# FFN of a transformer block by Strassen's seven products, with values turned by DMA in the attention

## The chip, the cores and the metric

The kernel runs on the 8 cores of one Trainium2 chip. Each core works on 2048 of the 16384 tokens and nothing is exchanged. The time is device microseconds of the slowest core, as the median of several executions.

## The reference

```python
xn = layernorm(x)                                  # x: 16384 x 2048, fp32
q, k, v = xn @ wq.T, xn @ wk.T, xn @ wv.T          # 16 heads of 128; q and k with rope
scores = einsum('bshd,bstd->bsht', q, k) / sqrt(128)       # head against head, of one token
attn = einsum('bsht,bstd->bshd', softmax(scores), v) @ wo.T
w_scale = max(mean(abs(wf)), 1e-6)
w_quant = clip(round(wf / w_scale), -1, 1)
a_scale = max(abs(xn), axis=-1)
x_quant = clip(round(xn * 127 / a_scale), -127, 127)
ffn = (x_quant @ w_quant.T) * w_scale * a_scale / 127
out = x + attn + ffn
```

The attention is over the 16 heads of one token. Rope turns all heads of a token alike, so the scores don't change by it and the kernel leaves it out. All five weights are 2048 x 2048.

## The kernel before

A core's 2048 tokens are two halves h = 0 and 1 of 1024. There are ten stages in a fixed order (STAGES): projections to Q, K and V (SQ, SK, SV) of half 0, the same of half 1, then the output projection (SO) and the FFN (SF) of half 0, and SO and SF of half 1. A stage has 32 groups: 16 blocks of 128 output features (ob), each for two tiles of 512 tokens (t). A group is 16 matmuls of 128x128 by 128x512 in one bank of mm (function project, L433). Four banks take turns, so a group waits for the eviction of the fourth group before it. A block of weights is a unit of W (five buffers). GpSimd's queue loads and casts the weights of the projections (w_load, L875), SP's queue the FFN's from the internal tensor wfq (f_load, L315).

The attention of half 0 runs beside the groups of (1, SQ) and that of half 1 beside (0, SO), in 32 steps of 32 tokens. Ahead of group s, TensorE computes the scores of batch s+2 (L458), turns the weights (L474) and the values (L477) of batch s into the bank tr, and mixes batch s-1 (L487). VectorE takes the negated row maxima (row_max, L632), copies the turned pair from tr (turned, L648) and inverts the sums (row_scale, L641). ScalarE takes four exponents with their sums (exponent, L817), copies the mix (mixed, L826), writes the mask into a bank of scores (mask_bank, L803), and evicts every other group of SQ, SK and SV (L794, L797). GpSimd scales the weights (norm, L889).

The FFN's weights wf come in 32 pieces of 128x1024, twice. First VectorE sums absolute values (abs_sum, L582) at the groups of SUM_AT: ten late in (0, SV) and 22 in the first attention. One fp32 matmul at WS_AT and weight_scale (L591 to L596) give the scale. Then quant_weight (L605, L608) makes ternary bf16 pieces at QUANT_AT, from the end of (1, SQ) on, and SP stores them to wfq. For the second FFN operand GpSimd subtracts the mean from a residual tile (centre_residual, L903), VectorE quantises it in three operations (quantise_tile, L660 to L665), beside SO; one buffer takes the tile in half 0, two in half 1.

In an FFN group ffn_out scales the bank with wsc and the row S on VectorE (L677), add_y adds it to the residual tile on GpSimd (L909) and SP stores the result. Every engine's program is one list written by hand; nothing but semaphores sets the time of a step. SP's queue does its loads and stores in the order written.

## Time and profile before

| | us |
|---|---|
| median of three timed runs (1208.91 to 1209.68) | 1209.02 |
| profiled execution | 1210.91 |
| its span, on the slowest core | 1209.4 |
| spans of the eight cores | 1205.8 to 1209.4 |
| TensorE busy | 1180.7 (98%) |
| VectorE busy | 561.3 (46%) |
| ScalarE busy | 286.5 (24%) |
| GpSimd busy | 350.0 (29%) |

The profile is of one execution. Busy times of TensorE contain the overlap of matmuls in its pipeline, so the distance between starts is what counts, and the chain of waits, which follows the work that ended last back to the start. Idle time of another engine costs nothing so long as TensorE does not wait for it.

### The profile page before, as it was taken

How to read it: one execution, taken by the hardware profiler on the slowest of the kernel's cores; microseconds unless marked ns; L12 is line 12 of the kernel's file. 1: busy time of each engine (PE TensorE's matmuls, PEld its weight loads, DVE VectorE, ACT ScalarE, POOL GpSimd, SP SyncE). 2: the span in 40 equal slices, each digit the busy share in tenths (PEclk: the TensorE clock that was granted, in tenths of full speed). 3: DMA queues.
4: the chain of work that ended last, by engine and by line, in shares of the span. 5: the costliest groups of instructions: out<-in, count | busy, mean ns of one | idle time of the engine just before them, and what ended most of it. 6: DMA issues, size and time to landing. Idle time of an engine off the chain costs nothing.

```text
span 1209.4 us, 18598 instructions; the slowest of 8 cores (1205.8 to 1209.4 us)
## 1 busy us (share of the span) xinstructions
PE 1180.7 (98%) x6300; PEld 569.3 (47%) x6300; DVE 561.3 (46%) x857; ACT 286.5 (24%) x810; POOL 350.0 (29%) x358
## 2 busy tenths in 40 slices
PE   4899999999999999999999999999999999999998
PEld 2444444444445555544444445555544444444443
DVE  5468512222436665743433306878722248773221
ACT  5655300000005666500000005555300000000000
POOL 0010012322323232211111104555433354432333
PEclk9999999999999999999999999999999999999999
DMA  9499556567986887799899764555366695443442
GB/s 256 115 210 246 115 103 128 115 120 157 178 198 155 189 182 153 182 208 193 197 181 205 152 132 93 126 110 137 112 176 226 210 222 86 84 124 128 158 149 79
DMA packets 64123, 190.15 MB, mean 157 GB/s; under 512 B 7584, under 2 KB 7712, under 8 KB 61984
## 3 DMA queue, kind: packets, MB, share of 16 engines
q0 software_dynamic: 18432, 67.12, 34.9%
q1 hardware_dynamic: 45600, 121.85, 32.7%
q8 instruction: 53, 0.87, 0.3%
q14 instruction: 38, 0.31, 0.1%
HBM read 230.85 MB, written 25.20 MB: 212 GB/s over the span
## 4 chain that ended last, share of the span: by engine, by line
PE 95%; DMA 3%; SPq 0%; DVE 0%; issue 0%; POOLq 0%; DVEq 0%
PE mm L433 91%; DMA KV<-x 3%; PE av L487 1%; PE tr L474 1%; PE tr L477 1%; PE sc L458 1%; DMA W<-wq 1%; SPq L269 0%; DVE KV L624 0%; POOLq L937 0%; PE sc L405 0%; DVE G L677 0%; PE sc L452 0%; SPq L338 0%; SPq L337 0%
## 5 line engine op out<-in xcount | busy, mean ns | idle before, releaser
L433 PE MATMUL mm<-R,W 128*128 128x512 bf16 x5120 | 1119.0, 379 | 3.2 <-DMA W<-wq 2.8
L433 PEld LDWEIGHTS mm<-R,W 128*128 128x128 bf16 x5120 | 498.1, 98 | 591.6 <-issue 6.3
L624 DVE CAST KV<-mm 128x512 bf16<-128x512 f32 x64 | 44.3, 692 | 256.9 <-PE mm L433 256.9
L797 ACT ACTIVATE KV<-mm 128x512 bf16<-128x512 f32 x64 | 38.2, 597 | 384.3 <-PE mm L433 384.3
L677 DVE SCALAR_TENSOR_TENSOR G<-mm,wsc,S 128x512 f32<-128x512 f32 x64 | 48.0, 751 | 171.1 <-PE mm L433 171.1
L817 ACT ACTIVATE G<-sc,nmax 128x128 bf16<-128x128 f32 x256 | 90.7, 366 | 110.2 <-DVE nmax L632 100.5
L889 POOL TENSOR_TENSOR G<-G,rsum 128x512 bf16<-128x512 bf16 x64 | 66.3, 1037 | 154.0 <-DVE rsum L641 154.0
L909 POOL TENSOR_TENSOR KV<-KV,G 128x512 f32<-128x512 f32 x60 | 76.0, 1267 | 119.9 <-DVE G L677 119.6
L903 POOL TENSOR_TENSOR G<-KV,BA 128x512 f32<-128x512 f32 x60 | 75.6, 1268 | 25.7 <-DMA KV<-xr 17.8
L875 POOL DMA_DIRECT2D W<-wv x32 | 24.4, 762 | 171.7 <-PE mm L433 167.9
L660 DVE TENSOR_TENSOR G<-G,BB 128x512 f32<-128x512 f32 x64 | 58.7, 918 | 25.1 <-POOL G L903 24.4
L875 POOL DMA_DIRECT2D W<-wk x32 | 22.0, 688 | 165.3 <-PE mm L433 165.1
L632 DVE TENSOR_REDUCE nmax<-sc 128x4 f32<-128x512 f32 x64 | 44.1, 689 | 33.2 <-PE sc L458 33.0
L875 POOL DMA_DIRECT2D W<-wq x32 | 18.0, 564 | 131.7 <-PE mm L433 93.9
L817 ACT ACTIVATION_READ_ACCUMULATOR G<-sc,nmax 128x1 f32 x256 | 52.0, 203 | 0.0
L575 DVE TENSOR_TENSOR R<-G,BB 128x512 bf16<-128x512 f32 x32 | 25.5, 805 | 46.6 <-POOL G L882 46.6
L648 DVE COPY G<-tr 128x1024 bf16<-128x1024 bf16 x64 | 43.6, 682 | 1.2 <-PE tr L477 1.1
L529 DVE BATCH_NORM_STATS2 stats<-KV 128x6 f32<-128x512 f32 x64 | 39.9, 679 | 8.5 <-DMA KV<-x 8.4
L826 ACT ACTIVATE R<-av 128x512 bf16<-128x512 f32 x64 | 38.9, 608 | 12.9 <-PE av L487 12.8
L882 POOL TENSOR_TENSOR G<-G,BA 128x512 f32<-128x512 f32 x32 | 40.6, 1275 | 0.6
L685 DVE TENSOR_TENSOR KV<-mm,KV 128x512 f32<-128x512 f32 x60 | 40.4, 674 | 0.2 <-issue 0.2
L875 POOL DMA_DIRECT2D W<-wo x32 | 18.6, 581 | 72.4 <-PE mm L433 65.3
(65 smaller groups left out, 582.4 us busy)
## 6 DMA issues: line engine op xcount, KB each, us to landing
G<-wf SPq DMA_DIRECT2D x37, 512.0 KB, 6.9
KV<-x SPq DMA_DIRECT2D x16, 1024.0 KB, 11.6
W<-wq POOLq DMA_DIRECT2D x32, 512.0 KB, 7.6
W<-wk POOLq DMA_DIRECT2D x32, 512.0 KB, 6.8
W<-wv POOLq DMA_DIRECT2D x32, 512.0 KB, 7.1
W<-wo POOLq DMA_DIRECT2D x32, 512.0 KB, 5.2
W<-wfq SPq DMA_DIRECT2D x32, 512.0 KB, 3.7
KV<-xr SPq DMA_DIRECT2D x60, 256.0 KB, 3.3
```

The source lines that it names most:

```text
L433: m = e.matmul(mm[n % 4][:], W[u % NW][:, c * 128:(c + 1) * 128], mov, start=(c == 0), stop=(c == KC - 1))
L624: e.tensor_copy(qk_out(h, stg_, ob, t), bank_view(n, stg_)).then_inc(v_ev, 1)
L632: e.tensor_reduce(nmax[:, n % 4, :], sc[b % 2][:].rearrange("p (j c) -> p j c", c=128), axis=AX.X, op=ALU.max, negate=True).then_inc(v_mx, 1)
L648: e.tensor_copy(ATV[b % 2], tr[:]).then_inc(v_tr, 1)
L660: e.tensor_tensor(buf, buf, BB[:, t * 512:(t + 1) * 512], ALU.mult).then_inc(v_dq, 1)
L677: e.scalar_tensor_tensor(tb[s % 2], mm[n % 4][:], wsc[:, 0:1], S[:, (s % 2) * 512:(s % 2 + 1) * 512], ALU.mult, ALU.mult).then_inc(v_ev, 1)
L817: m = e.activation(Abuf[b % 3][:, j * 128:(j + 1) * 128], sc[b % 2][:, j * 128:(j + 1) * 128], AF.Exp, bias=nmax[:, n % 4, j:j + 1], accum ...
L875: e.dma_start(out=W[u % NW][:], in_=w_in[stg_][u % NOB]).then_inc(d_w[u % NW], 16)
L882: e.tensor_tensor(xt[i % 2], xt[i % 2], BA[:, i // 16 * 512:i // 16 * 512 + 512], ALU.add).then_inc(g_xn, 1)
L889: e.tensor_tensor(A, A, rsum[:, n % 4, :].unsqueeze(2).to_broadcast([128, 4, 128]), ALU.mult).then_inc(g_norm, 1)
L903: e.tensor_tensor(tb[s % 2 if h else 0], y_tile(s), BA[:, (s % 2) * 512:(s % 2 + 1) * 512], ALU.add).then_inc(g_d, 1)
L909: e.tensor_tensor(y_tile(s), y_tile(s), tb[s % 2], ALU.add).then_inc(g_y, 1)
```

## The change

**The FFN.** For each half, features in and out and tokens are cut in two (x11, x12, x21, x22: first index the half of the 16 input chunks, second the tile of 512 tokens). The eight block products of a pair of output blocks (b, b+8) become seven, each of eight matmuls: m2 and m5 take blocks of x as they are, m4 x21-x11, m3 x12-x22, m1 X1 = x11+x22, m6 X6 = x12-x22+X1, m7 X7 = x21-x11+X1. They accumulate in two banks A and B per b, and m1 has its own; six former banks of attention and projection serve three b at a time. ScalarE keeps m2 (keep_m2), VectorE makes m2+m5-m1 (fb), and A and B are each read out twice: after m4 and m3 as they are, after m7 and m6 with fb added. SEQ is the order: products 2, 5, 4, 3 of b = 0, 1, 2 first, the rest of these, then 2, 5, 1, 4, 3, 7, 6 of each b.

**The token sums** are made on VectorE (sum_tokens) and GpSimd (sum_tokens_3, sum_tokens_7) beside the first products of the half.

**The factors of the weights** are seven per b and are stored in the order of SEQ. Quantised pieces come in fours (quad, in BB and S), and GpSimd makes five sums of them (factors). A load of W holds two factors, so a unit lasts two products of eight matmuls. Absolute sums are moved to the first K and V stages (SUM_AT), quantising to the groups from (1, SQ) + 1 on (QUANT_AT).

**The attention.** ScalarE issues a transposing DMA per batch (turn_values), from the values in KV to VT, two buffers. TensorE turns the weights only, VectorE copies 512 columns.

**Half 0's quantisation** has two buffers (tq). The row of scales is loaded into S after the last quantised tile, since S holds pieces and a buffer before.

```diff
+SEQ = [(b, m) for m in (2, 5, 4, 3) for b in range(3)]
+SEQ += [(0, 1), (1, 1), (0, 6), (1, 6), (0, 7), (1, 7), (2, 1), (2, 6), (2, 7)]
+SEQ += [(b, m) for b in range(3, 8) for m in (2, 5, 1, 4, 3, 7, 6)]
+Y_AT = {4: lambda b: 2 * (b + 8), 3: lambda b: 2 * b + 1, 7: lambda b: 2 * b,
+        6: lambda b: 2 * (b + 8) + 1}
+Y_ORDER = [Y_AT[m](b) for b, m in SEQ if m in Y_AT]
...
-SUM_AT = [INDEX[0, SV, 6 + p, 0] for p in range(10)]
-SUM_AT += [first(1, SQ) + s for s in range(22)]
-WS_AT = first(1, SQ) + 23
-QUANT_AT = [first(1, SQ) + 26 + k for k in range(6)]
-QUANT_AT += [first(1, SK) + 2 * k for k in range(26)]
+SUM_AT = [first(0, SK) + 8 + (5 * p) // 3 for p in range(32)]
+WS_AT = first(0, SK) + 62
+QUANT_AT = [first(1, SQ) + 1 + (11 * k) // 4 for k in range(32)]
 PIECES_AT = {}
 for _p, _n in enumerate(SUM_AT + QUANT_AT):
     PIECES_AT[_n] = _p
+QUAD = [(0, 0), (8, 1), (0, 1), (8, 0)]
...
-    ATV = [Gb[:, 1536 + 1024 * i:1536 + 1024 * (i + 1)] for i in range(2)]
+    AT = [Gb[:, 1536 + 512 * i:1536 + 512 * (i + 1)] for i in range(2)]
+    VT = [Gb[:, 2560 + 512 * i:2560 + 512 * (i + 1)] for i in range(2)]
     wf_late = [G[:, 1792:2816], BA[:]]
-    wqb = [BBb[:, 1024 * i:1024 * (i + 1)] for i in range(2)]
+    SBb = S[:].bitcast(BF16)
+    quad = [BBb[:, 0:1024], BBb[:, 1024:2048], SBb[:, 0:1024], SBb[:, 1024:2048]]
+    csum = Gb[:, 5632:6656]
     yx = [G[:, 1792 + 512 * i:1792 + 512 * (i + 1)] for i in range(2)]
     tb = [G[:, 2816:3328], G[:, 0:512]]
+    tq = [[tb[0], S[:, 0:512]], tb]
+    fbuf = [G[:, 512:1024], G[:, 1024:1536], BA[:, 0:512]]
...
+        def factor_store(b, m, buf, key):
+            e.dma_start(out=wfq_d[AT_SEQ[b, m]], in_=buf).then_inc(d_q[key], 16)
+        def quad_stores(k):
+            b = k // 4
             e.wait_ge(v_wq, 2 * k + 2)
-            if k >= 2:
-                e.wait_ge(d_wq[k % 2], 16 * (k // 2))
-            e.dma_start(out=wfq_d[k // 2, :, (k % 2) * 1024:(k % 2 + 1) * 1024],
-                        in_=wqb[k % 2]).then_inc(d_wq[k % 2], 16)
+            if k % 4 == 0:
+                factor_store(b, 3, quad[0], 0)
...
+        def finish_quad(b):
...
+            e.wait_ge(g_q, 5 * b + 4)
+            factor_store(b, 2, quad[0], 0)
+            e.wait_ge(g_q, 5 * b + 5)
+            factor_store(b, 5, quad[1], 1)
...
-            e.dma_start(out=W[u % NW][:], in_=wfq_d[ob]).then_inc(d_f[u % NW], 16)
+            e.dma_start(out=W[u % NW][:].rearrange("p (q c) -> p q c", q=2),
+                        in_=wfq_d[2 * ob:2 * ob + 2].rearrange("q p c -> p q c")
+                        ).then_inc(d_f[u % NW], 16)
...
+            b, m = SEQ[q]
+            u = unit(h, SF, q)
+            i = h * 8 + b
+            bank = M1_BANKS[b % 2] if m == 1 else BANKS[b % 3][m in (5, 3, 6)]
+            e.wait_ge(d_f[u % NW], 16 * LOADS[u])
...
+            if m == 4:
+                e.wait_ge(a_c2, i + 1)
+            elif m == 3:
+                e.wait_ge(v_e, i + 1)
+            elif m == 7:
+                e.wait_ge(v_y[0], i + 1)
+            elif m == 6:
+                e.wait_ge(v_y[1], i + 1)
+            for c in range(8):
+                if b == 0:
...
+                    e.wait_ge(key, h * of + each * c + more)
...
+                at = (q % 2) * 1024 + c * 128
+                r = e.matmul(bank, W[u % NW][:, at:at + 128], mov,
+                             start=(c == 0 and m in (1, 2, 5)), stop=(c == 7),
+                             skip_group_check=True)
+            r.then_inc(p_mm, 1)
...
-            for j in range(4):
-                m = e.transpose(tr[:, 512 + j * 128:512 + (j + 1) * 128],
-                                KV3[:, b, 1, j * 128:(j + 1) * 128], ident[:])
+                m = e.transpose(tr[:, j * 128:(j + 1) * 128],
+                                Abuf[b % 3][:, j * 128:(j + 1) * 128], ident[:])
             m.then_inc(p_tr, 1)
...
+            else:
+                e.wait_ge(v_ws, 1)
+            e.wait_ge(d_vt[b % 2], 16 * (n // 2 + 1))
...
-            e.tensor_copy(ATV[b % 2], tr[:]).then_inc(v_tr, 1)
+            e.tensor_copy(AT[b % 2], tr[:, 0:512]).then_inc(v_tr, 1)
...
+        def sum_tokens(h, which, k):
+            c = slice(2 * k, 2 * k + 2)
+            xq = XQ[h][:].rearrange("p (i c n) -> p i c n", i=2, n=HALF)
...
+            if which == 4:
+                if k == 0:
+                    e.wait_ge(v_xq, (h + 1) * NBATCH)
+                e.tensor_tensor(x21, x21, x11, ALU.subtract).then_inc(v_x4, 2)
+            elif which == 1:
+                if k == 0:
+                    e.wait_ge(v_xq, (h + 1) * NBATCH)
+                    e.wait_ge(p_mm, last(0, SO) + 1 if h == 0 else last(0, SF) + 1)
+                e.tensor_tensor(xs[:, X1, c, :], x11, x22, ALU.add).then_inc(v_x1, 2)
+            else:
+                e.wait_ge(g_x3, 8 * h + 2 * k + 2)
+                e.wait_ge(v_x1, 8 * h + 2 * k + 2)
+                e.tensor_tensor(xs[:, X6, c, :], x12, xs[:, X1, c, :], ALU.add
+                                ).then_inc(v_x6, 2)
+        def ffn_out(h, q):
+            b, m = SEQ[q]
+            i = h * 8 + b
+            A, B = BANKS[b % 3]
+            fb = fbuf[b % 3]
+            if m == 2:
+                return
+            e.wait_ge(p_mm, INDEX[h, SF, q, 0] + 1)
+            if m == 5:
+                e.wait_ge(a_c2, i + 1)
+                e.tensor_tensor(fb, B, fb, ALU.add).then_inc(v_e, 1)
+                return
+            if m == 1:
+                e.wait_ge(v_e, i + 1)
+                e.tensor_tensor(fb, M1_BANKS[b % 2], fb, ALU.subtract).then_inc(v_f, 1)
+                return
+            y = h * NBATCH + Y_ORDER.index(Y_AT[m](b))
+            k = (4, 3, 7, 6).index(m)
+            t = (0, 1, 0, 1)[k]
+            row = S[:, t * 512:(t + 1) * 512]
+            if y % NBATCH < 2:
...
-            if s >= 2:
-                e.wait_ge(g_y, h * NBATCH + s - 1)
-            e.scalar_tensor_tensor(tb[s % 2], mm[n % 4][:], wsc[:, 0:1],
-                                   S[:, (s % 2) * 512:(s % 2 + 1) * 512],
-                                   ALU.mult, ALU.mult).then_inc(v_ev, 1)
+            if y >= 2:
+                e.wait_ge(g_y, y - 1)
+            to = tb[y % 2]
+            if m in (4, 3):
+                e.scalar_tensor_tensor(to, A if m == 4 else B, wsc[:, 0:1], row,
+                                       ALU.mult, ALU.mult).then_inc(v_y[k], 1)
+                return
+            e.wait_ge(v_f, i + 1)
+            e.tensor_tensor(to, A if m == 7 else B, fb, ALU.add).then_inc(v_y[k], 1)
+            e.wait_ge(v_y[k], i + 1)
+            e.scalar_tensor_tensor(to, to, wsc[:, 0:1], row, ALU.mult, ALU.mult
+                                   ).then_inc(v_g, 1)
...
+                if ob == 0:
+                    for k in range(4):
+                        sum_tokens(h, 4, k)
+                ffn_out(h, ob)
+                if 3 <= ob < 7:
+                    sum_tokens(h, 1, ob - 3)
+                if 8 <= ob < 12:
+                    sum_tokens(h, 6, ob - 8)
...
+        def turn_values(h, b):
+            n = h * NBATCH + b
+            if b == 0:
...
+                e.wait_ge(v_wa, 33)
+            if h == 1 and b < 2:
+                e.wait_ge(p_av, NBATCH)
+            elif n >= 2:
+                e.wait_ge(p_av, n - 1)
+            e.dma_start_transpose(VT[b % 2].rearrange("p (g d) -> p g d", d=128),
+                                  KV3[:, b, 1, :]).then_inc(d_vt[b % 2], 16)
...
+        def keep_m2(h, q):
+            b, m = SEQ[q]
+            i = h * 8 + b
+            e.wait_ge(p_mm, INDEX[h, SF, q, 0] + 1)
...
+            e.activation(fbuf[b % 3], BANKS[b % 3][0], AF.Copy).then_inc(a_c2, 1)
...
                     mixed(ah, s - 1)
+                    if s + 1 < NBATCH:
+                        turn_values(ah, s + 1)
...
+        def factors(k):
+            b = k // 4
+            q11, q22, q12, q21 = quad
+            if k % 4 == 0:
+                return
+            e.wait_ge(v_wq, 2 * k + 2)
+            if k % 4 == 1:
...
+                e.tensor_tensor(csum, q11, q22, ALU.add).then_inc(g_q, 1)
+            elif k % 4 == 2:
+                e.tensor_tensor(q12, q12, q22, ALU.subtract).then_inc(g_q, 1)
+            else:
+                e.tensor_tensor(q21, q21, q11, ALU.subtract).then_inc(g_q, 1)
+                e.wait_ge(g_q, 5 * b + 3)
+                e.wait_ge(d_q[0], 16 * (2 * b + 1))
+                e.tensor_tensor(q11, q21, csum, ALU.add).then_inc(g_q, 1)
+                e.wait_ge(d_q[1], 16 * (2 * b + 1))
+                e.tensor_tensor(q22, q12, csum, ALU.add).then_inc(g_q, 1)
+        def sum_tokens_3(h, c):
+            e.wait_ge(v_xq, h * NBATCH + 2 * c + 18)
+            e.tensor_tensor(xblock(h, 0, 1, c), xblock(h, 0, 1, c), xblock(h, 1, 1, c),
+                            ALU.subtract).then_inc(g_x3, 1)
+        def sum_tokens_7(h, c):
+            e.wait_ge(v_x4, 8 * h + c + 1)
+            e.wait_ge(v_x1, 8 * h + c + 1)
+            e.tensor_tensor(xsum(h, X7, c), xblock(h, 1, 0, c), xsum(h, X1, c), ALU.add
+                            ).then_inc(g_x7, 1)
...
+                if ob == 0:
+                    for c in range(8):
+                        sum_tokens_3(h, c)
+                if SEQ[ob][1] in Y_AT:
+                    add_y(h, ob)
+                if 6 <= ob < 12:
+                    sum_tokens_7(h, ob - 6)
+                elif ob == 12:
+                    sum_tokens_7(h, 6)
+                    sum_tokens_7(h, 7)
```

ScalarE in the first attention: before, from an eviction of a projection on (R<-mm), the exponents (G,sums<-sc), the mix's copy (R<-av) and the mask (sc<-maskn).

```order
L794 ACTIVATE R<-mm 128x64x8
L817 ACTIVATE G,sums<-sc,nmax 128x128 x4
L826 ACTIVATE R<-av 128x4x16x8
L803 ACTIVATE sc<-maskn 128x512
L817 ACTIVATE G,sums<-sc,nmax 128x128 x4
```

The same place now.

```order
L1037 ACTIVATE R<-mm 128x64x8
L1075 ACTIVATE G,sums<-sc,nmax 128x128 x4
L1099 ACTIVATE R<-av 128x4x16x8
L1055 DMA_TRANSPOSE G<-KV 128x4x128
L1061 ACTIVATE sc<-maskn 128x512
```

A transposing DMA stands between the copy of the mix and the mask, once in each step.

VectorE where the FFN of half 0 begins: before, the last quantised tile, the last output of SO, then the 32 scalings.

```order
L660 TENSOR_TENSOR G<-G,BB 128x512
L663 TENSOR_SCALAR G<-G 128x512
L665 TENSOR_SCALAR R<-G 128x512
L685 TENSOR_TENSOR KV<-mm,KV 128x512
L677 SCALAR_TENSOR_TENSOR G<-mm,wsc,S 128x512 x32
```

And now.

```order
L849 TENSOR_TENSOR S<-S,BB 128x512
L852 TENSOR_SCALAR S<-S 128x512
L854 TENSOR_SCALAR R<-S 128x512
L921 TENSOR_TENSOR KV<-mm,KV 128x512
L867 TENSOR_TENSOR R<-R 128x2x512 x4
L889 TENSOR_TENSOR G<-sc,G 128x512
L872 TENSOR_TENSOR R<-R 128x1024
L889 TENSOR_TENSOR G<-av,G 128x512
L872 TENSOR_TENSOR R<-R 128x1024
L889 TENSOR_TENSOR BA<-mm,BA 128x512
L872 TENSOR_TENSOR R<-R 128x1024
L907 SCALAR_TENSOR_TENSOR G<-sc,wsc,S 128x512
```

Four sums stand ahead of the first eviction, and eight more between the evictions that follow. KV<-mm is the last output of SO in both.

GpSimd at the same place: before, residual tiles (L903), then the additions (L909) with loads of the next weights among them.

```order
L903 TENSOR_TENSOR G<-KV,BA 128x512 x3
L909 TENSOR_TENSOR G<-G 128x512 x2
L909 TENSOR_TENSOR KV<-KV,G 128x512 x21
L875 DMA W<-wo 128x2048
L909 TENSOR_TENSOR KV<-KV,G 128x512 x2
```

And now, with residual tiles (L1188), the eight sums for m3 (L1216), additions (L1235) and the sums for m7 (L1223).

```order
L1188 TENSOR_TENSOR G<-KV,BA 128x512
L1188 TENSOR_TENSOR S<-KV,BA 128x512
L1216 TENSOR_TENSOR R<-R 128x512 x8
L1235 TENSOR_TENSOR KV<-KV,G 128x512
L1223 TENSOR_TENSOR R<-R 128x512
L1235 TENSOR_TENSOR KV<-KV,G 128x512
L1223 TENSOR_TENSOR R<-R 128x512
L1235 TENSOR_TENSOR KV<-KV,G 128x512
L1223 TENSOR_TENSOR R<-R 128x512
```

Sixteen sums have come in, eight of them alternating with additions.

## Rows read from the trace of the kernel before

**Rows 1.** Head of the page; GB/s in 40 equal slices of the span.

```profile
span 1209.4 us, 18598 instructions; the slowest of 8 cores (1205.8 to 1209.4 us)
GB/s 256 115 210 246 115 103 128 115 120 157 178 198 155 189 182 153 182 208 193 197 181 205 152 132 93 126 110 137 112 176 226 210 222 86 84 124 128 158 149 79
```

**Rows 2.** The page's chain that ended last, shares of the span by line.

```profile
PE mm L433 91%; DMA KV<-x 3%; PE av L487 1%; PE tr L474 1%; PE tr L477 1%; PE sc L458 1%; DMA W<-wq 1%; SPq L269 0%; DVE KV L624 0%; POOLq L937 0%; PE sc L405 0%; DVE G L677 0%; PE sc L452 0%; SPq L338 0%; SPq L337 0%
```

**Rows 3.** The same chain in order of time: start us, us, what.

```profile
368.29 3.47 PE mm L433 x16
...
371.85 0.70 DVE KV L624
...
372.69 0.38 PE tr L474 x4
...
377.20 0.22 PE tr L477 x4
...
476.90 0.54 issue
...
477.95 0.38 PE av L487 x4
...
511.99 214.11 PE mm L433 x992
...
769.88 3.45 PE mm L433 x16
774.23 3.45 PE mm L433 x16
...
1204.78 0.76 DVE G L677
```

**Rows 4.** Instructions in time: start us, us, engine, line, operation [idle before].

```profile
420.31 0.60 ACT L794 ACTIVATE R<-mm 128x512 bf16<-128x512 f32 x1 [0.35 <-PE mm L433]
...
421.51 0.37 ACT L817 ACTIVATE G<-sc,nmax 128x128 bf16<-128x128 f32 x1 [0.60 <-DVE nmax L632]
...
423.38 0.62 ACT L803 ACTIVATE sc<-maskn 128x512 f32<-128x512 bf16 x1
...
426.21 0.37 ACT L817 ACTIVATE G<-sc,nmax 128x128 bf16<-128x128 f32 x1 [2.21 <-DVE nmax L632]
...
428.07 0.62 ACT L803 ACTIVATE sc<-maskn 128x512 f32<-128x512 bf16 x1
```

**Rows 5.** Stretches: us, then PE, PEld, DVE, ACT, POOL busy, PEclk, DMA share, GB/s.

```profile
420.00:429.00 9.00, 9.00 (x70) 5.17 (x69) 5.83 (x9) 5.57 (x21) 2.93 (x4) 1.00 0.80 175
...
372.00:511.00 139.00, 137.90 (x1008) 77.81 (x1009) 89.83 (x145) 86.74 (x326) 41.46 (x48) 1.00 0.79 177
...
873.00:983.00 110.00, 110.00 (x513) 49.83 (x511) 25.42 (x35) 0.60 (x1) 41.75 (x36) 1.00 0.72 204
```

**Rows 6.** Groups by line: busy us, mean ns of one, idle before and releaser.

```profile
L909 POOL TENSOR_TENSOR KV<-KV,G 128x512 f32<-128x512 f32 x60 | 76.0, 1267 | 119.9 <-DVE G L677 119.6 <-issue 0.2
...
L889 POOL TENSOR_TENSOR G<-G,rsum 128x512 bf16<-128x512 bf16 x64 | 66.3, 1037 | 154.0 <-DVE rsum L641 154.0
L660 DVE TENSOR_TENSOR G<-G,BB 128x512 f32<-128x512 f32 x64 | 58.7, 918 | 25.1 <-POOL G L903 24.4
...
L685 DVE TENSOR_TENSOR KV<-mm,KV 128x512 f32<-128x512 f32 x60 | 40.4, 674 | 0.2 <-issue 0.2
...
L608 DVE SCALAR_TENSOR_TENSOR BB<-BA,wsc,BB 128x1024 bf16<-128x1024 f32 x16 | 20.6, 1285 | 1.7
```

**Rows 7.** DMA issues: count, KB each, median us from issue to landing.

```profile
W<-wq POOLq DMA_DIRECT2D x32, 512.0 KB, 7.6
...
W<-wfq SPq DMA_DIRECT2D x32, 512.0 KB, 3.7
KV<-xr SPq DMA_DIRECT2D x60, 256.0 KB, 3.3
...
wfq<-BB SPq DMA_DIRECT2D x32, 256.0 KB, 5.9
...
BB<-rows SPq DMA_DIRECT2D x3, 512.0 KB, 12.2
S<-rows SPq DMA_DIRECT2D x2, 512.0 KB, 8.7
```

**Rows 8.** Line L269's issues of x: duration ns least/median/most, first and last start us.

```profile
L269 SPq DMA_DIRECT2D KV<-x x16: 327/359/739, 1.1 to 112.0; - x16
```

More of the change, by code:

```diff
@@ L42 @@
         GROUPS += [(0, SQ, ob, t) for ob in range(NW, NOB) for t in range(2)]
+    elif _st == SF:
+        GROUPS += [(_h, SF, q, 0) for q in range(NPROD)]
     else:
@@ L196, in build_nc @@
     d_wf = [sem(f"d_wf{i}") for i in range(2)]
-    d_wq = [sem(f"d_wq{i}") for i in range(2)]
+    d_vt = [sem(f"d_vt{i}") for i in range(2)]
+    d_q = [sem(f"d_q{i}") for i in range(5)]
     d_xr = [sem(f"d_xr{i}") for i in range(4)]
@@ L211, in build_nc @@
     v_ev = sem("v_ev")
+    a_c2 = sem("a_c2")
+    v_e = sem("v_e")
+    v_f = sem("v_f")
+    v_y = [sem(f"v_y{i}") for i in range(4)]
+    v_g = sem("v_g")
+    v_x1 = sem("v_x1")
+    v_x6 = sem("v_x6")
+    v_t = sem("v_t")
+    g_q = sem("g_q")
+    v_x4 = sem("v_x4")
+    g_x3 = sem("g_x3")
+    g_x7 = sem("g_x7")
     v_mx = sem("v_mx")
@@ L247, in wf_buf, with piece_src, xblock, xsum @@
     def wf_buf(p):
-        return (wf_early if p < 10 else wf_late)[p % 2]
+        return (wf_early if p < 32 else wf_late)[p % 2]
+    def piece_src(p):
+        if p < 32:
+            ob, part = p // 2, p % 2
+        else:
+            ob, part = QUAD[p % 4][0] + (p - 32) // 4, QUAD[p % 4][1]
+        return w_in[SF][ob, :, part * 1024:(part + 1) * 1024]
+    BANKS = [(sc[0][:], sc[1][:]), (tr[:].bitcast(F32), av[:]), (mm[0][:], mm[1][:])]
+    M1_BANKS = [mm[2][:], mm[3][:]]
+    XS = [R[1], R[2]]
+    def xblock(h, i, j, c):
+        at = (8 * i + c) * HALF + j * 512
+        return XQ[h][:, at:at + 512]
+    def xsum(h, k, c):
+        at = k * 4096 + c * 512
+        return XS[h][:, at:at + 512]
+    X1, X6, X7 = range(3)
+    XR_AT = {3: 0, 4: 2, 5: 4, 6: 6, 7: 8, 8: 12}
+    stored, count = {}, [0] * 4
+    for h in range(2):
+        for s in Y_ORDER:
+            count[s % 4] += 1
+            stored[h, s] = count[s % 4]
     def qk_out(h, st, ob, t):
@@ L352, in sync_prog @@
         load_row(BB, RSTD, 1, d_BB)
+        piece_load(0)
+        piece_load(1)
         for n in range(first(0, SK), first(0, SO)):
@@ L466, in turn @@
             e.wait_ge(g_norm, n + 1)
-            if b == 0:
-                for g in range(2):
-                    k = INDEX[h, SV, NOB - 1, g]
-                    e.wait_ge(evictor(k), EVICTED[k])
             if n >= 1:
```

258 lines of the change are left out of this document (172 added, 86 removed).

## The prediction

> **What bounds the kernel now.** I read the page's head first. The span is 1209.4 us [rows 1], the profiled execution took 1210.91 us, and the median of the three timed runs is 1209.02 us, so 1.5 us lie outside the span and the median is 1.9 us below this execution. I make the sum against the profiled execution and take 1.9 us off at the end.
>
> Then I read the chain that ended last. TensorE's projections (L433) hold 91% of it, and every other share of size is also TensorE's, but for the first loads [rows 2]. The stretch from 511.99 us is 992 matmuls with no gap, 214.11 us, so one costs 0.2158 us [rows 3]. In an attention step the projection of 16 matmuls starts 4.35 us after the one before (769.88 to 774.23): 3.45 us of it and four small groups of 0.22 us each (scores, weights turned, values turned, mix) [rows 3]. The full clock, 2.4 GHz, is granted in every stretch of [rows 5]. So what counts is how many matmuls are issued, until some other engine or transfer takes longer than they do.
>
> **Part 1, seven products for eight.** A half of the FFN is 32 groups of 16 matmuls, 512. It becomes 56 products of 8, 448, of the same shape. Two halves drop 128 matmuls: 128 x 0.2158 = **27.6 us** gained. All are taken at that price, since their shape stays 128x128 by 128x512.
>
> What hides the rest of this part? A product lasts 8 x 0.2158 = 1.73 us and seven of them 12.1 us. In that time VectorE has two additions, two scalings and two pairs of both, at 0.66 to 0.76 us each (the evictions of [rows 3, 6]): 8 operations, 5.7 us. GpSimd adds four tiles at 1.27 us [rows 6], 5.1 us; ScalarE copies one. From block 3 on that is half of what there is. The order 2, 5, 1, 4, 3, 7, 6 leaves at least one whole product between an eviction's input and the next use of the bank, 1.73 us against 0.9. I cost it at nothing; if that cover were gone, each late eviction would cost its 0.75 us.
>
> The first blocks are different, since the token sums are made beside them. Let t = 0 be the start of the half. VectorE first finishes quantising (t = 2.9) and makes four differences of 128x1024. Their price is bounded by 1.285 us (L608, same size) and 1.84 (twice L660's 0.918, which is taken beside GpSimd) [rows 6]; below nothing is excluded, as they are added work. At 1.3 they end at 8.2, and product 4 starts at 10.4. X1 and X6 then go between evictions: in products 8 to 11 VectorE has 0.75 + 1.3 = 2.05 us of work in 1.73, and X6 ends near t = 24; product 6 of block 0 starts at 24.2. GpSimd is later: from t = 13.4 it has six additions of 1.27 and eight sums of 1.04 (L889's rate [rows 6]) with 0.07 between, 16.9 us, to t = 30.3. Product 7 of block 0 starts at 27.6 and wants its eighth sum at 29.1. So TensorE waits 1.2 us; if GpSimd's sums and additions are slowed by a sixth beside VectorE's, 4, and if VectorE's sums go at L660's rate as well, 5. I take 2.5 us each half: **5 us** lost, ends 0 and 10.
>
> The row of scales in S is now loaded after the last quantisation, at t = 2.2, and wanted at 12.2. Such rows land in 8.7 to 12.2 us [rows 7]. VectorE has some 2 us in hand there, so 0, at most 2. The **tail** grows: the last product needs an addition before its scaling, 0.67 + 0.1: **0.8 us** lost [rows 3].
>
> **Part 2, values turned by DMA.** 64 groups of four transposes at 0.22 us (L477) leave TensorE [rows 3]: 64 x 0.222 = **14.2 us** gained, and the period becomes 4.13 us. VectorE copies 512 instead of 1024 elements of the bank, a gain off the path.
>
> The trace has no DMA issued by ScalarE and no transposing one. There are two prices. **Issue**: ScalarE stands still while it issues. Two attention steps hold 5.57 us of its work [rows 5] (rows at 421.51 to 424.00, 426.21 to 428.69 and one eviction of 0.60 [rows 4]), so in 8.26 us there is room for 1.34 us per issue; in the second attention, without evictions, for 1.64. SP's issues take 0.33 us for 128 rows and up to 0.74 for the 8 KB rows [rows 8], and this transfer is four blocks wide: bounds 0.33 and 4 x 0.43 = 1.7. I take 1.3 (four pieces at the low price), which just fits: **0**. **Landing**: the issue comes after the exponents and the mix's copy, about 3.3 us into step s, and the mix of step s+2 wants it at 8.7, so 5.4 us remain. The nearest row is 256 KB in 3.3 us (xr); the next, SBUF to HBM, 5.9 us; 512 KB in software queues 7.6 [rows 7]. This is 128 KB. I take 4.5 us, inside the cover: **0**.
>
> Four transposes take TensorE 0.22 us here [rows 3]. The Trainium skill speaks against moving them: it (VectorE: DVE Perf Modes, "The three transpose paths") puts a 128x128 block at 1309 ns on the DMA crossbar and advises TensorE where PSUM will do; four in a row would be 5.2 us, an estimate from that page, still inside 5.4 but without reserve, and the sum would stay. No run shown here has one.
>
> **Part 3, starts.** Before, turning waited for the last value eviction: 371.85 to 372.69, 0.84 us, plus the slower first group; so again near 734. The weight scale held TensorE from 476.90 to 477.95, 1.05 us, and its slower first mix [rows 3]. Together 3.5 us go. In their place the first mix waits for the first transfer (eviction 0.8, landing 4.5, wanted at 4.6): 0.75 us, twice. Net **2.0 us** gained.
>
> **Part 4, sums and quantising moved.** Taking absolute sums in the first K and V stages adds 512 KB every 5.75 us there, 91 GB/s. Piece traffic at 120 GB/s runs in the first attention now (DMA busy 0.79, [rows 5]) and TensorE does not wait, so 0. Quantising now lies in the first attention. After each fourth piece GpSimd makes three sums of 128x1024, 3 x 2.05 = 6.2 us (twice L889 [rows 6]), behind the norm of its step; the next norm is late by 3 us and has some 4 in hand. VectorE's next piece then waits for a store of the old one: the second sum ends 8.5 us after the step's start, the store lands 5.9 later [rows 7], and VectorE, due at 9.8, stands until 14.4, ahead of row_scale, row_max and the turned copy. The following turn comes 1.2 us late; with a landing under 4.6 not at all. This occurs twice in the attention (pieces 4 and 8): I take 0.5 each, **1 us** lost, ends 0 and 3. The six other times projections have four banks, 10 us, in hand. w_load stands behind these sums on GpSimd, with four units (27 us) in hand.
>
> **The sum.** -27.6 + 5 + 0.8 - 14.2 - 2.0 + 1 = -37.0. 1210.9 - 37.0 = 1173.9 for a profiled execution; 1209.0 - 37.0 = **1172 us** as a median. With all ends low (sums 0, factors 0, starts 3.5 gained) it is 1164.5, with all high (sums 10, scales 2, factors 3, starts 0) 1183.
>
> **Rivals.**
> A, ScalarE becomes the bound. With an issue of t us its step is 2.79 + t in the first attention and 2.49 + t in the second. At 1.7 us: 32 x 0.36 + 32 x 0.06 = 13.4, so 1185. At 2.0: 21 + 12 = 33, so 1205. For it: ScalarE has least to spare in the first attention, and four pieces can be dearer than four rows; against it: 0.33 us is what most issues cost.
> B, the other side: a transfer lands too late. The loop from one mix to the second after it passes through the transfer, so the step is (2.86 + L)/2. The gain of 37 us is gone when the step is 4.13 + 0.58 = 4.71, L = 6.6 us. At 7.6, the landing of W<-wq, the step is 5.23 and the time 1172 + 64 x 1.10 = 1242; at 7.0 it is 1223. For it: the DMA engines are 0.79 busy there [rows 5]; against: smaller transfers of SP land in 3.3 us.
> C, the factors arrive late. The FFN now takes 512 KB every 3.45 us, 152 GB/s, with 87 of results and 52 of residuals in the first half: 291 GB/s, where the page's best slice has 256 [rows 1] and this stretch has 204 at 0.72 busy [rows 5]. If 256 is the limit, 60 us stretch by 14%: 8 us, so 1180. Against: a load has 13.8 us and lands in 3.7 [rows 7], and the results may lag.
> D, the removal does nothing, as TensorE waits elsewhere for the same time: 1209. The gapless 992 speak against it.
>
> **Chances.** Forecast (1165 to 1183) 0.57; A 0.21 (of it 0.15 up to 1194); C 0.09; B 0.10, of which 0.08 is slower; D and others 0.03. The range 1166 to 1194 leaves out B, the far end of A, D, and a little below, 0.2 in all. A measurement of this kernel tells 0.2% (2.4 us) from no change: faster 0.90, within 0.02, slower 0.08.
>
> **What would show it.** The chain of waits after should hold 4992 large matmuls; steps of 4.13 us in both attentions, with ScalarE's issue rows at 1.3 us or less and landings under 5.4 us; no wait of TensorE's mix for DMA beyond the first; a wait of 1 to 5 us at the first product 7 of each half, on GpSimd; an FFN half of 97 to 102 us. Steps of over 4.2 us with ScalarE never idle say A, the mix waiting for DMA says B, products waiting for DMA say C. The forecast is wrong first in the issue and landing of the transposing transfer, which no row prices.

## The result and the profile after

The changed kernel is **slower**: 1228.2 us median, 1.0127 [1.0109, 1.0145] times the kernel before in the same session. 1172 was forecast. In some executions the cores of a die are granted a lower clock (here one of the four, of 1404 us; the others took 1218.6 to 1229.2), and such executions count in the medians given here but not in the ratios, which decide. The profiled execution took 1229.19 us. Its head, busy times and chain that ended last, beside [rows 1, 2]:

```profile
span 1227.6 us, 18819 instructions; the slowest of 8 cores (1197.1 to 1227.6 us)
...
PE 1155.1 (94%) x5916; PEld 545.8 (44%) x5916; DVE 624.6 (51%) x945; ACT 297.2 (24%) x826; POOL 475.0 (39%) x430
...
PE 75%; DMA 15%; DVE 3%; POOL 3%; issue 2%; SPq 1%; ACT 1%; ACTq 0%; POOLq 0%; DVEq 0%
PE mm L570 62%; DMA G<-KV 9%; PE mm L619 4%; PE sc L619 3%; DMA KV<-x 3%; PE tr L619 2%; DMA BA<-rows 2%; POOL R L1223 1%; PE av L619 1%; PE av L670 1%; POOL KV L1235 1%; DVE nmax L821 1%; DMA out<-KV 1%; PE sc L645 1%; ACT G L1075 1%
```

Two things to see. The chain was 91% one line of TensorE; now 9% is the transposing transfer (G<-KV), 2% a load of a row (BA<-rows). And the eight cores, which ended within 3.6 us of each other [rows 1], are spread over 30 us. The slowest counts.

I then cut the span at the first large matmul of each stage (slowest core; the last column is the median of the six cores whose trace holds every large matmul, as it is wherever a median core is named):

| stage | before | after | after, median core |
|---|---|---|---|
| (1, SQ), first attention | 138.7 | 150.3 | 145.6 |
| (0, SO), second attention | 138.0 | 150.2 | 139.9 |
| (0, SV) and (1, SV) | 225.5 | 223.4 | |
| (0, SF) | 110.5 | 104.4 | 105.3 |
| (1, SO) | 110.5 | 119.8 | 119.0 |
| (1, SF) | 110.5 | 103.8 | 103.7 |
| tail | 5.1 | 6.2 | |

Attentions +23.8, V stages -2.1, FFN halves -12.8, (1, SO) +9.3, tail +1.1, the rest -1.1: +18.2 us, the difference of the spans.

**In the attentions** TensorE waits for the transfers. The line that issues them, then three pieces of the chain in time and what GpSimd's queue issued:

```profile
L1055 ACTq DMA_TRANSPOSE G<-KV x64: 1188/1192/2253, 372.0 to 886.3; - x64
...
  PE av L670: 27.1, 13
...
DMA to landing us min/median/max: 2.5/5.2/13.5
```

```profile
373.34 8.24 DMA G<-KV
...
382.30 4.87 PE mm L570 x16
...
387.84 3.45 PE mm L570 x16
...
393.25 7.84 DMA G<-KV
```

```profile
373.06 0.59 POOL L1155 DMA_DIRECT2D W<-wq  x1
...
381.15 0.59 POOL L1155 DMA_DIRECT2D W<-wq  x1
...
391.86 0.59 POOL L1155 DMA_DIRECT2D W<-wq  x1
```

The issue holds ScalarE for 1.19 us. The median landing, 5.2 us, is inside the cover of 5.4. But landings are of two kinds. The transfers issued at 373.34, 382.47 and 393.25, just behind a weight load of 512 KB, land in 8.2, 6.6 and 7.8 us; those between (372.04, 377.61, 388.82) in 2.6, 4.5 and 2.5. All landings are counted from the start of the issue. Over all 64: the 24 issued less than 2 us after a weight load (or up to 0.3 us before one) land in 7.1 us at the median and 23 of them after 5.4; the other 40 in 3.9 at the median and 8 of them after 5.4. Thirteen of 64 are waited for, 27.1 us. And after some of the waits the clock is lower for a while; the stretch from 382 to 388 us, columns as in [rows 5]:

```profile
382.00:388.00 6.00, 6.00 (x33) 2.88 (x32) 0.61 (x2) 2.29 (x7) 1.03 (x1) 0.75 0.91 232
```

Granted 0.75 of 2.4 GHz, so part of this stretch at 1.2; the 16 matmuls at its start took 4.87 us, not 3.45. This happened behind four of the thirteen waits, those of 2.4, 5.0, 4.2 and 2.9 us; behind one of 3.0 us and the shorter ones 16 matmuls took 3.46 to 3.61.

**In the FFN's first products** TensorE, VectorE and GpSimd in time (half 0, which starts at 893 us):

```profile
921.04 0.59 PE L619 MATMUL sc<-R,W 128*128 128x512 bf16 x2 [1.86 <-DVE R L876]
...
926.12 0.38 PE L619 MATMUL sc<-R,W 128*128 128x512 bf16 x1 [1.68 <-POOL R L1223]
927.74 0.58 PE L619 MATMUL sc<-R,W 128*128 128x512 bf16 x1 [1.24 <-POOL R L1223]
928.84 0.58 PE L619 MATMUL sc<-R,W 128*128 128x512 bf16 x1 [0.52 <-POOL R L1223]
```

```profile
897.13 1.19 DVE L852 TENSOR_SCALAR S<-S 128x512 f32<-128x512 f32 x1
...
899.54 0.68 DVE L921 TENSOR_TENSOR KV<-mm,KV 128x512 f32<-128x512 f32 x1
900.14 4.76 DVE L867 TENSOR_TENSOR R<-R 128x1024 bf16<-128x1024 bf16 x4
...
905.42 0.67 DVE L872 TENSOR_TENSOR R<-R 128x1024 bf16<-128x1024 bf16 x1
...
919.34 0.75 DVE L907 SCALAR_TENSOR_TENSOR G<-mm,wsc,S 128x512 f32<-128x512 f32 x1 [1.23 <-POOL G L1235]
920.01 0.89 DVE L876 TENSOR_TENSOR R<-R 128x1024 bf16<-128x1024 bf16 x1
```

```profile
892.28 11.47 POOL L1216 TENSOR_TENSOR R<-R 128x512 bf16<-128x512 bf16 x8
...
911.96 1.71 POOL L1235 TENSOR_TENSOR KV<-KV,G 128x512 f32<-128x512 f32 x1
```

Product 6 waits 1.86 us for VectorE's sum, product 7 three times for GpSimd's, 3.44 together. VectorE's sum (L876) is itself held up by GpSimd: it stands behind a scaling (L907) that waits 1.23 us until one of GpSimd's additions (L1235) has freed the output buffer. VectorE's rounding (L852) takes 1.19 us beside GpSimd's differences (L1216) and 0.43 in the median of its line; the differences of L867 between 0.68 and 1.64, where the sums of L872, of the same shape and made while GpSimd stood idle, take 0.67; GpSimd's addition 1.71 where [rows 6] have 1.27. The Trainium skill (GPSIMD Engine Reference, Specifications) says that GpSimd shares its way to SBUF with VectorE's operations of two SBUF inputs or of a two-port mode. These rows agree: the eviction at 899.54 (L921), with one input in PSUM, keeps its 0.68 us in the middle of GpSimd's differences.

**In (1, SO)** the chain runs through a row broadcast into BA, and ends at a group's eviction bank:

```profile
984.63 8.04 DMA out<-KV
...
994.34 19.52 DMA BA<-rows
...
1014.06 1.26 POOL G L1188
```

```profile
1018.90 6.43 PE L570 MATMUL mm<-R,W 128*128 128x512 bf16 x19 [6.96 <-DVE G L921]
```

The row of means that centre_residual wants is behind a store in SP's queue, is issued at 994, and takes 19.5 us beside five weight loads. [rows 7] have such rows at 8.7 to 12.2. Before, the same row was issued at 875 us; now BA holds one of the buffers fb during the FFN, so the load has to stand behind the block that uses it last. The prediction's part on moved steps didn't have this load.

### The profile page after: what moved, and what is told of

The parts are those of the page before. It is cut to its first block, busy times and chain, and to the rows that moved or that the text cites. A ratio compares the mean times of both kernels' runs of the same rounds, so it can differ in the third digit from the quotient of the medians.

```text
span 1227.6 us, 18819 instructions; the slowest of 8 cores (1197.1 to 1227.6 us)
## 1 busy us (share of the span) xinstructions
PE 1155.1 (94%) x5916; PEld 545.8 (44%) x5916; DVE 624.6 (51%) x945; ACT 297.2 (24%) x826; POOL 475.0 (39%) x430
## 4 chain that ended last, share of the span: by engine, by line
PE 75%; DMA 15%; DVE 3%; POOL 3%; issue 2%; SPq 1%; ACT 1%; ACTq 0%; POOLq 0%; DVEq 0%
PE mm L570 62%; DMA G<-KV 9%; PE mm L619 4%; PE sc L619 3%; DMA KV<-x 3%; PE tr L619 2%; DMA BA<-rows 2%; POOL R L1223 1%; PE av L619 1%; PE av L670 1%; POOL KV L1235 1%; DVE nmax L821 1%; DMA out<-KV 1%; PE sc L645 1%; ACT G L1075 1%
## 5 line engine op out<-in xcount | busy, mean ns | idle before, releaser
L570 PE MATMUL mm<-R,W 128*128 128x512 bf16 x4096 | 905.1, 382 | 9.1 <-DVE G L921 7.0
L570 PEld LDWEIGHTS mm<-R,W 128*128 128x128 bf16 x4096 | 399.5, 98 | 482.8 <-issue 21.9
L1235 POOL TENSOR_TENSOR KV<-KV,G 128x512 f32<-128x512 f32 x60 | 80.2, 1338 | 84.5 <-DVE G L907 55.8
L619 PE MATMUL sc<-R,W 128*128 128x512 bf16 x288 | 67.5, 382 | 9.1 <-POOL R L1223 6.9
L619 PE MATMUL mm<-R,W 128*128 128x512 bf16 x320 | 72.9, 381 | 0.0
L1155 POOL DMA_DIRECT2D W<-wv x32 | 21.2, 662 | 133.3 <-PE mm L570 133.3
L1188 POOL TENSOR_TENSOR G<-KV,BA 128x512 f32<-128x512 f32 x45 | 56.8, 1266 | 35.6 <-DMA KV<-xr 18.3
L849 DVE TENSOR_TENSOR G<-G,BB 128x512 f32<-128x512 f32 x48 | 51.7, 1076 | 28.4 <-POOL G L1188 28.4
L1094 ACT ACTIVATE G<-sc 128x512 f32<-128x512 f32 x6 | 3.6, 597 | 234.7 <-PE sc L619 234.7
L670 PE MATMUL av<-G 128*128 128x128 bf16 x256 | 25.5, 224 | 28.0 <-DMA G<-KV 27.1
L619 PEld LDWEIGHTS mm<-R,W 128*128 128x128 bf16 x320 | 31.5, 98 | 38.5 <-issue 1.3
L619 PEld LDWEIGHTS sc<-R,W 128*128 128x128 bf16 x288 | 28.2, 98 | 45.2 <-issue 12.5
```

Of the source, the lines that this page charges most:

```text
L570: m = e.matmul(mm[n % 4][:], W[u % NW][:, c * 128:(c + 1) * 128], mov, start=(c == 0), stop=(c == KC - 1))
L619: r = e.matmul(bank, W[u % NW][:, at:at + 128], mov, start=(c == 0 and m in (1, 2, 5)), stop=(c == 7), skip_group_check=True)
L849: e.tensor_tensor(buf, buf, BB[:, t * 512:(t + 1) * 512], ALU.mult).then_inc(v_dq, 1)
L1155: e.dma_start(out=W[u % NW][:], in_=w_in[stg_][ob]).then_inc(d_w[u % NW], 16)
L1188: e.tensor_tensor(tq[h][s % 2], y_tile(s), BA[:, (s % 2) * 512:(s % 2 + 1) * 512], ALU.add).then_inc(g_d, 1)
L1235: e.tensor_tensor(y_tile(s), y_tile(s), tb[y % 2], ALU.add).then_inc(g_y, 1)
```

## The experiments

Each is a change of the kernel after, if not said otherwise. Stage times are of the slowest core.

**1. Turning by TensorE again**, all else as after.

```diff
+            for j in range(4):
+                m = e.transpose(tr[:, 512 + j * 128:512 + (j + 1) * 128],
+                                KV3[:, b, 1, j * 128:(j + 1) * 128], ident[:])
...
-                        turn_values(ah, s + 1)
```

> The changed kernel with its values turned by TensorE again (the FFN and its sums as changed). Theory L (the transposing transfers land late, and cost 36 us beside the 14 they save): both attentions take about the 140 us of before instead of 150.6 each, so the time falls from 1228 by some 21 us to about 1206. Rival F (the attentions are long because factors and sums of the weights were moved into the first of them): the first attention stays near 150, the second too, and the time stays within 5 us of 1228.

1209.35 us, 0.9985 [0.9975, 0.9996]. The attentions are at 138.1 and 138.0 again; (0, SF) 105.6, (1, SO) 119.8, (1, SF) 103.8 stay. So the turning is the loss, and the sums and the row take 23.8 of the 27 us that the seven products give. The factors' place costs nothing while TensorE turns: the first attention is at 138.1, and was at 138.7 before.

**2. The turning alone, on the kernel before.**

```diff
+            e.dma_start_transpose(VT[b % 2].rearrange("p (g d) -> p g d", d=128),
+                                  KV3[:, b, 1, :]).then_inc(d_vt[b % 2], 16)
...
-            for j in range(4):
-                m = e.transpose(tr[:, 512 + j * 128:512 + (j + 1) * 128],
```

> The kernel before with the values turned by DMA on ScalarE's queue, and nothing else changed. Theory L: each attention grows from 140 to about 150 us, so 1209 becomes about 1229; transfers land in 5 us at the median and 8 to 13 at worst, and the mix waits for them. Rival F: without the moved work the transfers land within 5.4 us, the steps are 4.13 us, and the time falls to 1195 to 1198.

1255.27 us, 1.0366 [1.0322, 1.0411]: worse than in the kernel after, and worse than theory L had it, but in one attention only. The first attention takes 182.1 us, the second 140.0, the FFN its 110.5. The pieces of wf pass through the first attention here. The wait, from the list of waits (us in total, times, longest):

```profile
PE av L483 <- DMA G<-KV: 36.0, 10, 8.5
```

**3. The transfer issued a step earlier**, into the slot of the batch's own keys, which are free once the scores are made; four semaphores in place of two.

```diff
-                        turn_values(ah, s + 1)
+                if s + 2 < NBATCH:
+                    turn_values(ah, s + 2)
...
-            e.dma_start_transpose(VT[b % 2].rearrange("p (g d) -> p g d", d=128),
+            e.wait_ge(p_sc, n + 1)
+            e.dma_start_transpose(KV3[:, b, 0, :].rearrange("p (g d) -> p g d", d=128),
```

> The changed kernel with each transposing transfer issued one step earlier: batch s+2 in step s, into the slot of its own keys, which the scores have read by then. The transfer has some 9 us to land instead of 5. Theory L (only the lateness costs): most waits go, the attentions come to 133 to 137 us each, and the time to 1195 to 1203. Rival C (ScalarE's 1.19 us per issue, or the crossbar traffic, slows the rest): the attentions stay above 145 us and the time above 1215.

1216.85 us, 1.0029 [1.0005, 1.0052]. Landings are 2.4 / 4.4 / 22.3 us (least, median, most); the median core's attentions take 141.6 and 139.3. More cover helps by 11 us, but not against 22. The result lies between the two expectations: at the median core the attentions are under 145 us, but the time is over 1215.

**4. No token sums**: they are left out, and the products take plain blocks of x.

```diff
-                        sum_tokens(h, 4, k)
...
-                        sum_tokens_3(h, c)
...
-                 mov = {1: lambda: xsum(h, X1, c), 2: lambda: xblock(h, 0, 0, c),
+                 mov = {1: lambda: xblock(h, 0, 0, c), 2: lambda: xblock(h, 0, 0, c),
```

> The changed kernel without its 40 token sums (12 on VectorE and 16 on GpSimd in each half are what is left out; the products take blocks of x as they are). Theory S (the sums, slowed beside each other, hold product 6 and product 7 of the first blocks): the two FFN halves fall from 104.4 and 102.2 us to 97 to 98, 12 to 13 us in all, and the time from 1228 to 1215 or so. Rival D (the products themselves wait for factors or banks): the halves stay over 101 us.

1209.81 us, 0.9992 [0.9966, 1.0017]. What is left out is 28 operations in each half, 56 in all, not 40. The halves take 97.0 and 96.7 us, where before has 110.5: 27.3 us for the 128 matmuls. With sums they take 104.4 and 103.8, so the sums cost 14.5. (1, SO) stays at 120.2.

**5. Thin weight loads**: in (1, SQ) and (0, SO) a load brings 32 of 2048 columns.

```diff
+            k = 32 if (h, stg_) in ((1, SQ), (0, SO)) and ob >= 0 else D
-            e.dma_start(out=W[u % NW][:], in_=w_in[stg_][ob]
+            e.dma_start(out=W[u % NW][:, 0:k], in_=w_in[stg_][ob, :, 0:k]
```

> The changed kernel with the weight loads of (1, SQ) and (0, SO) cut to 32 of 2048 columns, so that GpSimd's queue carries next to nothing in the attentions; the projections then use old weights. Theory Q (a transposing transfer waits behind a weight load that was issued just before it): landings fall from alternately 2.5 to 5 and 7 to 13 us to 2.5 to 4 for all that have no such load beside them, and the mix hardly waits. Rival P (it is SP's traffic of pieces and residuals): landings stay as they are, 5.2 us at the median with a tail over 7.

One execution, 1212.9 us. The issuing line, one of the full loads that run near the first attention's end, and a transfer behind it:

```profile
L1055 ACTq DMA_TRANSPOSE G<-KV x64: 1205/1206/2253, 371.1 to 869.4; - x64
...
  PE av L670: 8.8, 4
...
DMA to landing us min/median/max: 2.5/2.7/16.4
```

```profile
474.09 0.59 POOL L1156 DMA_DIRECT2D W<-wk  x1
...
477.44 16.36 DMA G<-KV
```

The median landing falls from 5.2 to 2.7 us. Five landings are left above 7 us. Four lie where the loads are full again (W<-wk, of the next stage); the fifth, 7.2 us at 426.67, has no weight load in flight beside it but two of SP's transfers, a piece of wf and a store to wfq. So the weight loads make most of the tail and SP's traffic a part. In the second attention nothing lands later than 5.2 us, and yet a step takes 4.36, not 4.13: a second limit.

**6. The kernel before without turning of values**: TensorE mixes them unturned, no transfer in its place.

```diff
-                m = e.transpose(tr[:, 512 + j * 128:512 + (j + 1) * 128],
-                                KV3[:, b, 1, j * 128:(j + 1) * 128], ident[:])
...
-                             ATV[b % 2][:, 512 + j * 128:512 + (j + 1) * 128],
+                             KV3[:, b, 1, j * 128:(j + 1) * 128],
```

> The kernel before with the turning of the values left out altogether (the mix takes them as they lie; its result is another). It shows what 256 transposes are worth with no transfer in their place. By TensorE's count both attentions fall from 138 to about 132 us and the time by 14 to 195 parts in 1209, that is to about 1195. Theory O (in the second attention a loop of GpSimd and VectorE, residual tile, quantisation, row_scale, norm, next residual tile, lasts 4.36 us a step and stood hidden behind TensorE's 4.35): the first falls to about 132, the second stays at 138 to 139, and the time is about 1202.

1202.93 us, 0.9933 [0.9917, 0.9949]. The first attention takes 132.0 us, a gain of 6.7 of the 7.1 that its transposes weigh; the second 136.7, a gain of 1.3. The chain in time there, pieces of one turn of 4.36 us:

```profile
779.34 1.28 POOL G L900
...
780.72 0.70 DVE G L657
...
781.51 0.44 DVE G L660
...
782.05 0.06 DVE R L662
...
782.39 0.18 DVE rsum L638
...
782.72 0.05 POOL G L886
...
782.77 0.95 issue
783.72 1.27 POOL G L900
```

GpSimd centres a tile (L900), VectorE quantises it and then inverts the sums (L638), GpSimd scales the weights with them (L886, its remaining time stands as "issue"), and only then centres the next. This loop had hidden just behind TensorE's own work: the stage takes 136.7 us by it, 138.0 by TensorE before.

**7. The same, with GpSimd centring before it scales**: the loop is cut.

```diff
+            if stg_ == SO:
+                centre_residual(h, 2 * ob + t)
             if (h, stg_) in ATT_STAGE:
                 s = 2 * ob + t
                 if s + 2 < NBATCH:
                     norm(ATT_STAGE[h, stg_], s + 2)
-            if stg_ == SO:
-                centre_residual(h, 2 * ob + t)
```

> The same, and GpSimd's centre_residual stands ahead of norm in each step of the second attention, so that the loop no longer passes through row_scale and norm. Theory O: the second attention falls to 132 to 133 us too, 6 us less than without the reorder, about 1196. If the loop is not the cause, it stays at 138 to 139 and the time at 1202.

1197.62 us, 0.9884 [0.9867, 0.9902]; the second attention takes 131.1 us, and its chain is TensorE's alone, a step of 4.12 us:

```profile
782.91 3.45 PE mm L433 x16
786.36 0.22 PE sc L458 x4
786.58 0.22 PE tr L474 x4
786.81 0.22 PE av L484 x4
787.03 3.02 PE mm L433 x14
```

**8 and 9. All token sums on VectorE**, the differences tile by tile beside SO, and BA's row placed six products earlier in SP's queue. In 8 TensorE turns the values, as in 1; in 9 the DMA does, as in 3.

```diff
-                        sum_tokens(h, 4, k)
+                    difference(h, 31)
+                    for k in range(4):
+                        sum_tokens(h, 1, k)
...
-                        sum_tokens_3(h, c)
...
-                if h == 0 and (b, m) == (6, 6):
+                if h == 0 and (b, m) == (6, 2):
```

> Values turned by TensorE, the differences for products 3 and 4 made on VectorE tile by tile beside the output projection, X1, X6 and X7 on VectorE at the start of the half with GpSimd idle, and the row of means for the second residual loaded two products of the sixth block earlier. If the sums, the late row and the late transfers are all that ate the gain: attentions 140 us, FFN halves 97 to 98, the second output projection 111, so 1181 to 1186. If the removal of 128 matmuls is given back elsewhere: over 1195.

> The same with the values turned by DMA, issued one step earlier into the slot of the keys. If the early issue hides all landings: 1168 to 1175. If landings of 10 us and more still show: 1175 to 1190. Slower than the TensorE version: the transfer is no gain in this place even with the lead.

1194.23 us, 0.9873 [0.9858, 0.9888], and 1195.84, 0.9883 [0.9855, 0.991]. Both are faster than the kernel before, and both miss the times hoped for (1181 to 1186, and 1168 to 1190). (1, SO) is back at 110.5 us in both, (1, SF) at 96.7: there row and sums cost nothing any more. But the sums have moved part of their cost into the second attention, whose later half now has a difference of VectorE in each step: in 8 it takes 140.6 us where run 1 has 138.0, in 9 143.5 at the median core where run 3 has 139.3. It is the loop of run 6 again, with the difference (L889) in it and a step of 4.7 us:

```profile
829.19 1.27 POOL S L1203
...
832.24 0.06 DVE R L889
...
832.58 0.18 DVE rsum L836
...
833.90 1.27 POOL G L1203
```

In 8, (0, SF) takes 107.4 on the slowest core, for products wait 7.3 us for wfq:

```profile
975.35 3.40 PE L619 MATMUL tr<-R,W 128*128 128x512 bf16 x8 [5.60 <-DMA W<-wfq]
```

In 9 it takes 96.8, but the attentions 144.8 and 143.3. There TensorE's mix waits 9.5 us for transfers, five times, and 6.5 us, fourteen times, for ScalarE's copy of the mix.

**10 and 11. GpSimd centres first** in 9 (as in 7); and then pieces quantised late as well.

```diff
-QUANT_AT = [first(1, SQ) + 1 + (11 * k) // 4 for k in range(32)]
+QUANT_AT = [first(1, SQ) + 24 + 3 * k for k in range(3)]
+QUANT_AT += [first(1, SK) + 2 * k for k in range(29)]
```

> The version with the sums on VectorE and the early transfer (1195.8 before), with centre_residual ahead of norm. Theory O: the second attention falls from 143 to 133 to 136 us and the time to about 1188. If the late landings bound it instead, it stays within 2 us of 1195.8.

> The same with quantising moved out of most of the first attention (pieces 0 to 2 late in it, the other 29 every second group of the K and V stages), so no group of three GpSimd sums of 2.1 us and no wait for their stores lies beside attention steps. If these cost what the trace shows, about 1.5 to 2 us at each of two places, and their traffic delays transfers: the first attention falls from 138.6 to 132 to 135 us, the time by 4 to 6. If not: same time as the version before it.

10 missed: 1202.32 us, 0.9911 [0.9877, 0.9944], not told apart from 9, landings up to 26.0 us on the slowest core. The second attention falls only from 143.5 to 141.8 us at the median core, not to 133 to 136: cutting the loop, worth 5.6 us in run 7, is worth little where the values are turned by DMA. The first attention, which this edit doesn't touch, takes 144.6 at the median core where 9 has 138.6, so its landings alone vary by 6 us from one execution to another. 11 is the best here: **1186.25 us**, 0.9785 [0.9768, 0.9803]. With the late quantising the first attention takes 132.8 us, on the slowest core (152.0 in 10) and on the median core (144.6 in 10, 138.6 in 9). That is also 5.3 us less than the 138.1 that it takes with TensorE's turning (runs 1 and 8): here the transfer is worth its place. The second takes 150.8 (median core 141.8). There VectorE has become dear, as the second row of its scaling line says:

```profile
span 1186.9 us, 18871 instructions; the slowest of 8 cores (1174.4 to 1186.9 us)
...
L849 DVE TENSOR_TENSOR S<-S,BB x16: 678/1532/2158, 747.6 to 876.9; 128x512 f32<-128x512 f32 x16
...
PE av L670 <- DMA KV<-KV: 12.0, 2, 10.4
```

The median is 1.53 us; unhindered it takes 0.68. And two late transfers still cost this core 12 us.

**12. Half and half**: 11 with the first attention turned by DMA, the second by TensorE, and the norm first.

```diff
-                if s + 2 < NBATCH:
+                if s + 2 < NBATCH and ah == 0:
                     turn_values(ah, s + 2)
```

> The version with late quantising, values of the first attention turned by DMA with the early issue, those of the second turned by TensorE again, and norm ahead of centre_residual as before. In the second attention TensorE then takes 138 to 141 us on every core, where the transfer left 142 at the median and 151 on the slowest core, because VectorE's quantising and late transfers bound it. Expected: first attention 133, second 138 to 141, 1180 to 1184 us. If the transfer is worth its place there after all, it is slower than 1186.

1188.84 us, 0.9798 [0.9781, 0.9816], not told apart from 11, and over the 1180 to 1184 expected. The second attention takes 140.7 us (the median core too), but (0, SF) 109.2 on the slowest, for the same late loads of wfq as in 8. They are late in the two runs whose second attention is turned by TensorE, and not in 9 to 11; why, no run shows.

## Why the prediction was wrong

By its own terms. The last column is the difference of stages between the kernels named.

| term | predicted | measured | from |
|---|---|---|---|
| seven products | -27.6 | -27.3 | 4 against before |
| token sums | +5 | +14.5 | after against 4 |
| values turned | -14.2 | -8.0 | 6 against before |
| issue, landing, factors | 0, 0, +1 | +31.8 | after against 6 |
| starts | -2.0 | -2.1 | the V stages |
| tail | +0.8 | +1.1 | after against before |
| BA's row | no term | +9.3 | after against before; gone in 8, 9 |
| rest | | -1.1 | |
| sum | -37.0 | +18.2 | |

**Products: right**, in price and in cover; with the sums gone no product waits.

**Token sums: mis-sized**, 14.5 us where the upper end was 10. The places were right (the first product 7, on GpSimd, and X6 on VectorE), and 5.3 us of waits in half 0 are rows above; most of the other 2 is the clock after them (granted 0.89 and 0.94 in the two ten-microsecond stretches around 920 to 940). What failed was taking the two engines' prices as nearly independent. I allowed "a sixth"; the rounding went from 0.43 to 1.19 us. So, by the prediction's clock (t = 0 at 893.5 us), VectorE ended its quantising at 6.1 and not 2.9, its differences at 11.4 and not 8.2, and GpSimd began its additions at 15.8 and not 13.4. Its six additions and eight sums took 19.4 us and not 16.9, and ended at 35.2 and not 30.3.

**Values turned: the gain was too large.** "The period becomes 4.13 us" holds in the first attention and fails in the second, where GpSimd and VectorE have a loop of 4.36 in the steps shown, 136.7 us in the stage. It was in the trace of before, and I had looked only at who releases TensorE, not at who comes next. Run 7 shows it by cutting it.

**Issue: right**, 1.19 us for 1.3. Rival A did not happen in the kernel after (0.7 us of waits for ScalarE's copy of the mix); with the transfer issued earlier some of it shows, 6.5 us in run 9.

**Landing: this is the step that failed.** I took one number, 4.5 us, against a cover of 5.4. The median came near, 5.2. But it is a distribution: 31 of the 64 land after 5.4 us, 17 after 7, the last after 13.5. Two things then multiply it: TensorE waits for each late one and gets nothing back from an early one, and of eight cores the one that its late ones cost most counts. Rival B had the mechanism, but priced it as if every landing were 6.6 us or more, and so gave it 0.10. Its formula isn't what happened; no step was uniformly late. Of the 31.8 us, 27.1 are waits in the list; the four groups of 16 matmuls behind the waits of 2.4, 5.0, 4.2 and 2.9 us took 6.4 more than 3.45 each. That is 33.5, near the 31.8; no run separates the two. That full weight loads on GpSimd's queue make most of the tail is shown by run 5, in one execution (its transfer at 426.67 and run 2, where pieces of wf are in flight beside them, point to SP's traffic as well); how they do it inside the DMA engines stays open. The Trainium skill (VectorE: DVE Perf Modes, "The three transpose paths") has 1309 ns for a block, by my estimate 5.2 us for four: measured are 2.5 us for all four when undisturbed. That estimate meets neither these nor the late ones of over 7 us. Its advice (the same page, "Rules for kernel authors"), TensorE where PSUM will do, was right for the kernel after, which run 1 beats by 1.4%. It isn't borne out by the other pairs: 8 and 9 are not told apart, nor 11 and 12, and in the first attention of 11 the transfer gains 5.3 us.

**Factors: +1 fell.** With TensorE's turning the early pieces cost nothing (run 1). With the DMA's they cost more than 1: from 9 or 10 to 11 the first attention of the median core gains 5.8 or 11.8 us, and 9 and 10 are the same there but for the spread of landings. Whether by their stores, which share the DMA engines, or by VectorE's and GpSimd's time, the runs don't separate. So part of the 31.8 is theirs, by way of landings.

**BA's row: overlooked.** The rule that each moved step's DMAs count against each queue was applied to S's row and to the stores, not to this one.

**Starts.** That -2.1 meets -2.0 is in part luck. The V stages hold only the wait of the turning for the last eviction. The weight scale and the wait for the first transfer lie in the attentions, and so in the 31.8; without a transfer, in run 1, the first attention gained 0.6.

**Rival C** took 0.3 us in the kernel after, but 7.3 us in run 8.
